# Filler matmuls in the fronts, raw scores in the dispatched rows, and an expert table loaded one stage earlier

### What does this kernel compute?

```python
x = x + 0.5 * L0_ffn(layernorm(x))     # 32 experts, 8 chosen per token, and a shared expert
x = x + L0_attn(layernorm(x))          # gated attention in chunks
x = x + 0.5 * L0_ffn(layernorm(x))
x = x + 0.5 * L1_ffn(layernorm(x))     # 8 experts, one chosen per token
x = x + L1_attn(layernorm(x))          # retention
x = x + 0.5 * L1_ffn(layernorm(x))

# L0_ffn
scores = sigmoid(x @ router.T)
_, idx = top_k(scores + bias, 8)
w = take_along_axis(scores, idx, 1)
w = w / (w.sum(-1) + 1e-20) * 2.5
routed = sum over the chosen experts, up to 256 tokens each, of
         w * (silu(min(g, 7)) * clip(u, -7, 7)) @ down[e].T
shared = (silu(x @ shared_gate.T) * (x @ shared_up.T)) @ shared_down.T

# L1_ffn
e = argmax(x @ router_w + router_b)
y = gelu((x + 0.1 * game_emb[e]) @ w1[e] + b1[e]) @ w2[e] + b2[e]
```

### What was edited?

Four things change. In routed stages the dispatched rows carry the raw scores; the bias is added on GpSimd, the sum of the chosen scores and its inverse are taken on VectorE beside the experts' steps 4 to 8, and the factor is applied when the sum tables are reloaded: by VectorE for the even table, in eight instructions per piece, and by ScalarE for the odd one, ahead of VectorE's addition. The table of experts becomes one tile of the program, loaded once in the second routed stage and scaled once. In all four fronts TensorE runs matmuls on constants (128 rows, 512 columns, bf16) into a bank that is not read. The diff, cut to its core:

```diff
+        self.filler_bf = self.sbuf("filler_bf", [P, BANK], BF16)
+    def load_experts(self, sp):
+        sp.dma_start(self.experts[:, :, 0:B2_AT], self.dram["L1_ffn_in"]).then_inc(self.experts_loaded, 16)
+        sp.dma_start(self.experts[:, :, B2_AT:W2_AT],
+                     self.dram["L1_ffn_b2"].broadcast_to([P, E1, H])).then_inc(self.experts_loaded, 16)
+        sp.dma_start(self.experts[:, :, W2_AT:], self.dram["L1_ffn_w2"]).then_inc(self.experts_loaded, 16)
...
 # routed_moe, sync
-                    sp.wait_ge(weights_ready, ONE + n + 1)
-                    sp.dma_start(rows_dram[:, piece(n), H:ROW], weights[:, piece(n), :]).then_inc(rows_stored, 16)
+                    sp.wait_ge(scores_ready, ONE + PIECE // GROUP * (n + 1))
+                    sp.dma_start(rows_dram[:, piece(n), H:ROW], scores[:, piece(n), :]).then_inc(rows_stored, 16)
...
                 if prepares:
                     m.signals[prepares].set_again(sp)
+                    sp.wait_ge(x_updated, ONE + 2)
+                    m.load_experts(sp)
 # routed_moe, vector
                 for n in range(PIECES):
-                    chained(nc.vector.tensor_tensor(biased[:], scores[:, at, :], bias[:].unsqueeze(1).broadcast_to(wide),
-                                                    ALU.add))
+                    dve.wait_ge(biased_ready, ONE + n + 1)
...
-                    chained(nc.vector.tensor_tensor(rest[:], picked[:, at, :], scores[:, at, :], ALU.mult))
-                    chained(nc.vector.tensor_reduce(total[:], rest[:], AX, ALU.add))
...
-                    nc.vector.scalar_tensor_tensor(weights[:, at, :], rest[:], 0.5 * ROUTED_SCALE,
-                                                   inverse[:].unsqueeze(2).broadcast_to(wide),
-                                                   ALU.mult, ALU.mult).then_inc(weights_ready, 1)
+                def add_scores(n):
+                    chained(nc.vector.tensor_tensor(rest[:], picked[:, piece(n), :], scores[:, piece(n), :], ALU.mult))
+                    chained(nc.vector.tensor_reduce(total[:, piece(n)], rest[:], AX, ALU.add))
+                def invert():
+                    chained(nc.vector.tensor_scalar(total[:], total[:], 1e-20, None, ALU.add))
+                    chained(nc.vector.reciprocal(factor[:], total[:]))
+                    nc.vector.tensor_scalar(factor[:], factor[:], 0.5 * ROUTED_SCALE, None, ALU.mult).then_inc(factors_ready, 1)
...
+                    if 4 <= n < 4 + PIECES:
+                        add_scores(n - 4)
+                    if n == 4 + PIECES:
+                        invert()
...
                     dve.wait_ge(reloaded[n], ONE + 16)
-                    nc.vector.tensor_tensor(m.x[:, piece(n), :], xn[:, piece(n), :], m.x[:, piece(n), :],
-                                            ALU.add).then_inc(x_updated, 1)
+                    for t in range(PIECE * n, PIECE * n + PIECE):
+                        last = nc.vector.scalar_tensor_tensor(m.x[:, t, :], xn[:, t, :], factor[:, t:t + 1], m.x[:, t, :],
+                                                              ALU.mult, ALU.add)
+                    last.then_inc(x_updated, 1)
...
-                    dve.wait_ge(reloaded_odd[n], ONE + 16)
+                    dve.wait_ge(odd_scaled, ONE + n + 1)
                     nc.vector.tensor_tensor(m.x[:, piece(n), :], odd_sums[:, piece(n), :], m.x[:, piece(n), :],
                                             ALU.add).then_inc(x_updated, 1)
 # routed_moe, scalar
+                act.wait_ge(factors_ready, ONE + 1)
+                for n in range(PIECES):
+                    act.wait_ge(reloaded_odd[n], ONE + 16)
+                    for t in range(PIECE * n, PIECE * n + PIECE):
+                        last = nc.scalar.activation(odd_sums[:, t, :], odd_sums[:, t, :], ACT.Copy, scale=factor[:, t:t + 1])
+                    last.then_inc(odd_scaled, 1)
 # routed_moe and top1_moe, tensor
+                def fill(count):
+                    for _ in range(count):
+                        nc.tensor.matmul(filler_bank, m.ones_bf[:], m.filler_bf[:], start=True, stop=True)
+                fill(8)
                 pe.wait_ge(small_loaded, ONE + SMALL)
...
                     transposed(i, i % 2)
+                    fill(2)
...
                 routed(GROUPS - 1, (GROUPS - 1) % 2)
+                fill(16)                     # 14 in top1_moe
...
 # routed_moe, gpsimd
+                def add_bias(n):
+                    pool.wait_ge(scores_ready, ONE + PIECE // GROUP * (n + 1))
+                    nc.gpsimd.tensor_tensor(biased[:, n % 2], scores[:, piece(n), :],
+                                            bias[:].unsqueeze(1).broadcast_to([P, PIECE, E0]), ALU.add).then_inc(biased_ready, 1)
...
 # top1_moe, sync
-                sp.dma_start(experts[:, :, 0:B2_AT], dram["L1_ffn_in"]).then_inc(experts_loaded, 16)
-                sp.dma_start(experts[:, :, B2_AT:W2_AT], dram["L1_ffn_b2"].broadcast_to([P, E1, H])).then_inc(experts_loaded, 16)
-                sp.dma_start(experts[:, :, W2_AT:], dram["L1_ffn_w2"]).then_inc(experts_loaded, 16)
 # top1_moe, tensor, behind the front
                 last.then_inc(ranks_summed, 1)
+                fill(1)
...
                 pe.wait_ge(ranks_ready, ONE + 1)
+                fill(2)
                 find(0)
...
                 last.then_inc(owner_summed, 1)
+                fill(2)
                 add_up(0)
                 find(1)
+                fill(3)
                 add_up(1)
```

More of the change, by code:

```diff
@@ L113 @@
         "xt_summed xt_ready logits_summed scores_ready route picked_ready chosen_ready chosen_shifted "
-        "weights_ready rows_stored counts_summed count_ready before_summed before_ready ranks_summed "
+        "biased_ready factors_ready odd_scaled rows_stored counts_summed count_ready before_summed before_ready ranks_summed "
         "ranks_ready reached_ready found_summed late_ready index_summed spare_ready slots gt_summed "
@@ L128 @@
     "top1_moe": (
-        "ln_stats_ready ln_step ln_root_ready small_loaded experts_loaded cleared emb_scaled xn_ready "
+        "ln_stats_ready ln_step ln_root_ready small_loaded cleared emb_scaled xn_ready "
         "xn_stored xt_summed xt_ready logits_summed route onehot_ready counts_summed totals_summed "
@@ L167, in __init__ @@
         self.zeros = self.sbuf("zeros", [P, 10 * P], F32)
+        self.experts_loaded = nc.alloc_semaphore("experts_loaded")
         self.signals = {kind: Signals(self, kind) for kind in ("routed_moe", "gated_attention")}
@@ L172, in __init__, with expert_table @@
         self.signals["retention"] = Signals(self, "retention", self.signals["routed_moe"].handles)
+    def expert_table(self):
+        self.experts = self.sbuf("experts", [P, E1, EXPERT_COLS], F32)
+    def load_experts(self, sp):
[3 more added lines that the diff above has]
+        sp.dma_start(self.experts[:, :, W2_AT:], self.dram["L1_ffn_w2"]).then_inc(self.experts_loaded, 16)
     def sbuf(self, name, shape, dtype, ctx=None):
@@ L331, in _ @@
             nc.vector.memset(m.ones_row8[:], 1.0).then_inc(derived, 1)
+            nc.vector.memset(m.filler_bf[:], 1.0).then_inc(derived, 1)
             dve.wait_ge(const_loaded, 16)
@@ L364, in routed_moe @@
         xn_t = s.sbuf("xn_t", [P, TOKENS])
-        scores, weights = (s.sbuf(n, [P, TILES, E0]) for n in ("scores", "weights"))
-        biased, rest = (s.sbuf(n, [P, PIECE, E0]) for n in ("biased", "rest"))
+        scores = s.sbuf("scores", [P, TILES, E0])
+        biased, rest = s.sbuf("biased", [P, 2, PIECE, E0]), s.sbuf("rest", [P, PIECE, E0])
         top = s.sbuf("top", [P, PIECE, TOPK])
-        total, inverse = (s.sbuf(n, [P, PIECE]) for n in ("total", "inverse"))
+        total, factor = (s.sbuf(n, [P, TILES]) for n in ("total", "factor"))
         picked = s.sbuf("picked", [P, TILES, E0], BF16)
@@ L391, in routed_moe @@
         (small_loaded, expert_loaded, tails_set, sum_cleared, xn_ready, xt_summed, xt_ready, logits_summed, scores_ready,
-         route, picked_ready, chosen_ready, chosen_shifted, weights_ready, rows_stored) = s.sems(
+         route, picked_ready, chosen_ready, chosen_shifted, biased_ready, factors_ready, odd_scaled, rows_stored) = s.sems(
             "small_loaded expert_loaded tails_set sum_cleared xn_ready xt_summed xt_ready logits_summed scores_ready "
-            "route picked_ready chosen_ready chosen_shifted weights_ready rows_stored")
+            "route picked_ready chosen_ready chosen_shifted biased_ready factors_ready odd_scaled rows_stored")
         (counts_summed, count_ready, before_summed, before_ready, ranks_summed, ranks_ready, reached_ready,
@@ L419, in routed_moe @@
         shared_bank = m.banks[:, 7, 0:UNIT * H]
+        filler_bank = m.banks[:, 4, :]
         dispatch = dram["dispatch0"]
@@ L492, in reach @@
                                             ALU.is_gt).then_inc(reached_ready, 1)
-                wide = [P, PIECE, E0]
```

(71 more changed lines are left out.)

### What did one profiled run look like?

One profiled execution on the slowest core, in us unless ns is written; L12 is line 12 of the kernel. 1 busy time (PEld: TensorE's weight loads), 2 busy tenths in 40 slices (PEclk: granted clock), 3 DMA queues, 4 the chain that ended last, 5 costly groups with the idle time before them and its releaser, 6 DMA issues. The chain is left out here.

```text
span 1173.4 us, 24381 instructions
## 1 busy us (share of the span) xinstructions
PE 794.3 (68%) x8708; PEld 636.3 (54%) x8708; DVE 569.5 (49%) x1809; ACT 350.6 (30%) x891; POOL 598.1 (51%) x586
## 2 busy tenths in 40 slices
PE   2556766724969999847366766606788729779982
PEld 2544655622536666637245655506688618758872
DVE  7734422127646666579444312245544256645532
ACT  2311221103943343233111211102355414225551
POOL 0378888860036666400578888830477600027771
PEclk9999997665979999876557976755799959759997
DMA  7953333362000000008833333376111130241125
GB/s 232 230 123 46 46 49 45 44 111 73 1 1 2 0 0 0 2 1 224 221 47 44 48 46 46 41 159 221 44 53 53 43 80 1 76 173 48 53 50 158
DMA packets 115842, 86.01 MB, mean 73 GB/s; under 512 B 17778, under 2 KB 106100, under 8 KB 115124
## 3 DMA queue, kind: packets, MB, share of 16 engines
q1 hardware_dynamic: 86196, 55.89, 17.2%
q0 software_dynamic: 29568, 29.12, 14.5%
HBM read 50.70 MB, written 34.28 MB: 72 GB/s over the span
## 5 line engine op out<-in xcount | busy, mean ns | idle before, releaser
L841 POOL DMA_INDIRECT sum<-s_y,s_index x128 | 205.0, 1602 | 39.0 <-issue 35.7
L1473 POOL DMA_INDIRECT s_xs<-normed,s_source x78 | 77.7, 996 | 186.8 <-DVE s_target L1561 163.7
L820 POOL DMA_INDIRECT s_got<-dispatch,s_index x128 | 127.3, 995 | 49.1 <-issue 35.7
L1487 POOL DMA_INDIRECT token_out<-s_y,s_target x78 | 77.6, 995 | 38.5 <-DVE s_y L1582 19.6
L572 DVE TENSOR_TENSOR s_y<-banks,s_weight 128x512 f32<-128x512 f32 x32 | 22.1, 691 | 153.1 <-POOLq L838 132.3
L1636 ACT ACTIVATE s_h_t<-banks,s_current 128x128 f32<-128x128 f32 x312 | 88.7, 374 | 4.6 <-PE banks L1734 4.0
L1748 PE MATMUL banks<-s_experts,s_h_t 128*128 x624 | 84.4, 278 | 2.7 <-DVE s_y L1582 2.7
L1734 PE MATMUL banks<-s_xs_t,s_current 128*128 128x128 f32 x624 | 84.3, 279 | 0.0
L1734 PEld LDWEIGHTS banks<-s_xs_t,s_current 128*128 128x128 f32 x624 | 80.9, 201 | 0.4
L1748 PEld LDWEIGHTS banks<-s_experts,s_h_t 128*128 128x128 f32 x624 | 75.8, 191 | 3.9 <-issue 3.4
L743 PE MATMUL banks<-s_gate_up,s_got_t 128*128 128x128 f32 x256 | 57.2, 393 | 22.0 <-ACT s_got_t L638 22.0
(11 more groups left out here) (276 smaller groups left out, 1821.9 us busy)
## 6 DMA issues: line engine op xcount, KB each, us to landing
sum<-zeros SPq DMA_DIRECT2D x4, 2048.0 KB, 13.1
s_experts<-in_L_ffn_in SPq DMA_DIRECT2D x2, 2068.0 KB, 9.7
s_gate_up<-in_L_ffn_gate_up SPq DMA_DIRECT2D x2, 2048.0 KB, 9.3
dispatch<-s_xn SPq DMA_DIRECT2D x8, 512.0 KB, 9.0
s_down<-in_L_ffn_down SPq DMA_DIRECT2D x4, 1024.0 KB, 11.2
s_xn<-sum SPq DMA_DIRECT2D x8, 512.0 KB, 6.2
s_xn_t<-sum SPq DMA_DIRECT2D x8, 512.0 KB, 6.9
normed<-s_xn SPq DMA_DIRECT2D x8, 512.0 KB, 3.8
```

What stands on the lines that cost most here:

```text
L820: pool.indirect_dma_start(got[:, step % RING, n % GROUP, :], None, dispatch, bass.IndirectOffsetOnAxis(ap=index[:, n:n + 1], axis=0)).then ...
L841: pool.indirect_dma_start(sums[expert % 2], bass.IndirectOffsetOnAxis(ap=index[:, c:c + 1], axis=0), y[:, step % 2, c % GROUP, :], None, c ...
L1473: pool.indirect_dma_start(xs[:, n % XRING, :], None, normed, bass.IndirectOffsetOnAxis(ap=source[:, n:n + 1], axis=0)).then_inc(gathered[n ...
L1487: pool.indirect_dma_start(dram["token_out"], bass.IndirectOffsetOnAxis(ap=target[:, n:n + 1], axis=0), y[:, n % RING, :], None).then_inc(r ...
```

### How fast was the old version?

| what | value |
|---|---|
| median of three runs | 1178.17 us |
| the profiled execution: time, span | 1175.21 us, 1173.4 us |
| busy: PE, VectorE, ScalarE, GpSimd | 68%, 49%, 30%, 51% |
| indirect scatter-add of a routed stage (L841), mean | 1602 ns, 128 of them |
| indirect gather of a routed stage (L820), mean | 995 ns, 128 of them |
| indirect gather, scatter of a one-expert stage (L1473, L1487), mean | 996 ns, 995 ns, 78 each |
| eight activations of 128x128 (L1636) at 1053.35 us | 2.17 us |
| start to start of two find matmuls (384 columns, bf16), at 1049.37 and 1049.69 us | 0.32 us |
| the same at 1056.19 and 1056.36 us | 0.17 us |
| wait of the first scatter of the last stage for y (L1487 at 1056.87 us) | 3.35 us |

### What did the forecast say?

GpSimd's indirect transfers were taken to set the length once begun, with TensorE at half clock ahead of them; 17 us from one-expert and 3 us from routed stages gave 1178 - 20 = 1158 us; predicted 1159 us, range 1145 to 1186.

### Did it help?

Run time stayed within half a per cent, down by 0.4%.

The changed kernel takes 1175.63 us (median of 20 executions, 1161.43 to 1180.82) against 1176.61 us before. The medians lie 1 us apart; the ratio of the averages is 0.996, 95% interval [0.9941, 0.998]. So the change bought 0.4% at most, and not the 1.6% that was forecast. The 20 times aren't spread evenly: 8 lie between 1161.4 and 1168.0 us, 12 between 1175.1 and 1180.8 us, and none between. Before, 20 executions lie between 1173.8 and 1179.7 us. The profiled execution (1177.93 us, span 1176.1 us) belongs to the longer group. The mean granted clock of an execution is 0.822 to 0.835 in the shorter group and 0.807 to 0.822 in the longer one.

What follows compares the result with a forecast made beforehand.

Steps and rivals of the forecast that it cites:

- a group with two fillers at full clock: Fronts of one-expert stages: four tiles with two fillers take about 1.7 us instead of 2.46, saving 8 x 0.75 = 6 us per front.
- strongest way to slower: All four fronts: fillers don't raise the clock, groups grow 0.85 us, closing fillers overrun; about 8 us lost each, 1208 us; slower 0.17.
- The one-expert stages: Two stages: 6 us saved in each front plus 2.5 us behind it, 8.5 us twice, 17 us in all.
- the 2.5 us behind it: One-expert stages, after the front: shorter finds and first hidden matmuls, and most of the first scatter's 3.35 us wait for y gone.
- The routed stages: Two stages: 4 us gained ahead of the gather, some 2.3 us per piece paid at the tail; net 1.5 us twice, 3 us.
- The early table: Table of experts loaded ahead: claimed to remove almost no wait.

### Why was the prediction wrong?

**What was right.** TensorE's half clock did pace the fronts of the one-expert stages: where the clock rose or held, their first gather came 28.0 to 29.2 us behind the stage's start, where it had come after 34.4 us. The forecast said about 1.7 us for a group with two fillers at full clock, and it measured 1.71 us; it said 0.85 us more per group for fillers at half clock, and it measured 3.31 - 2.46 = 0.85 us.

**The step that failed: the clock was taken to rise and stay up in all four fronts.** In the profiled execution it did in three. In the last front it fell from full to 0.50 at about 1012 us and stayed there for 24 us, with TensorE busy for 23.88 of 24.10 us. There the fillers cost about what the forecast's strongest way to slower (fillers that don't raise the clock) had priced at 8 us per front: with those of the last stage alone taken out, the stage went from 169.0 to 162.0 us and the kernel to 1169.42 us. That way was offered for all four fronts or none (and its 1208 us is 2 us short of four times 8 us); it came true in one front, in a part of the executions.

**The main cause of the measured outcome.** The last front's clock falls in some executions and holds in others. The changed kernel's 20 times form two groups with medians of 1163.65 us (8) and 1177.8 us (12); the distance of 14.2 us is that of a last stage with the clock down (169.0 us) and one with it held (155.3 us, in the run with sixteen leading fillers). So in 12 of 20 executions the last front gives back what the other fronts won, and the median hardly moves. One execution of the longer group has a trace by stage; for the other eleven the last front is inferred from this distance and from their mean granted clock, 0.807 to 0.822 against 0.822 to 0.835 in the shorter group. With sixteen instead of eight leading fillers in that stage, which leave no pause ahead of the transposes, four of four executions took 1163.2 to 1166.2 us, and in the one that was traced the clock held at 1.00 from the start of the stage to about 1031 us, behind all eight groups.

Why only that front: the others begin at half clock and rise from there. In the first one-expert stage the eight fillers last 3.19 us and reach the first transposes; in the routed stages they leave 0.95 and 1.11 us idle, until a load arrives, and the clock rises all the same. The last front begins at full clock behind retention, the fillers are through in 1.67 us, and TensorE idles for 1.60 us. Without fillers it idles for 5.42 us there, and in all three traces of that kind (the kernel before, and the changed kernel without the last stage's fillers and without any) the front ran at half clock: its first eight transposes took 2.18 us in each. After 1.60 us the clock fell in one trace and held in another (finished weights in the rows, the same eight fillers); with no pause it held. So the pause may open the way for a fall but doesn't force it. That closing it is what keeps the clock isn't shown, since sixteen fillers also mean more work ahead of the groups. The Trainium skill, "TensorE: Matmul & The Clock Gate", section "Part 1: The HAM clock gate", says that the number of matmuls that one kernel runs at the lower clock at its start varies from run to run. These executions vary too, but by a whole front late in the kernel: 8 and 12 of 20 lie on either side, 14.2 us apart.

**The one-expert stages, mis-sized.** Even in its shorter group the changed kernel gained 13.0 us (1176.61 to 1163.65 us) and not 20. The one-expert stages were to gain 8.5 us each, 6 in the front and 2.5 behind it. With finished weights in the rows and eight leading fillers they gained 160.32 - 154.05 = 6.3 us and 161.8 - 153.4 = 8.4 us; with raw scores and sixteen leading fillers in the last one, 160.32 - 154.44 = 5.9 us and 161.8 - 155.3 = 6.5 us. The front delivers its 6 us (5.2 to 6.4 us to the first gather in these two traces), but of the 2.5 us behind it only 0.2 to 1.9 us come. In the last stage that follows the clock again: where it held, the first scatter waited 1.68 us for y, and the gain was 1.9 us; where it fell at about 1031 us, the scatter waited 2.63 us, against 3.35 us before, and the gain was 0.5 us. In the changed kernel's own profile the first one-expert stage gained only 3.3 us, with 5.8 us in its front; what it loses behind isn't explained.

**The routed stages, wrong in sign.** They were to gain 1.5 us each: 4 ahead of the gather, less 2.3 at the end (1.7 by that sum). The gather came 2.4 us earlier, held by the transfer of the scores (6.81 us of wait), and the end grew by 3.4 us in the first and 2.9 us in the second stage, of which 2.55 us are the first piece's scaling on ScalarE. The stages became 1.6 and 0.5 us longer. With finished weights put back and fillers and table kept, they took 261.6 and 262.3 us, 1.2 us less in all and as long as before the change (261.3 and 261.7 us): fillers alone gained nothing in the routed stages. That kernel took 1160.25 us in its lower group, 3.4 us under the changed kernel's, though the kernel before was itself 1.15 us faster beside that run. Neither part moves the gather alone: it came at 34.7 us before, at 34.4 us with raw scores and no fillers, at 34.4 us with fillers and finished weights, and at 32.3 us with both. VectorE's 4.9 us per piece of eight tiles (27.38 to 32.28 us in the trace before) and TensorE's 2 x 2.46 us were the same pace, and both had to go.

**The fillers as a whole** are worth 1180.65 - 1164.23 = 16.4 us, from the changed kernel without any filler to the one with sixteen leading ones in the last stage. The early table wasn't tried alone. In the trace before, VectorE waits 0.9 us in all for the scaled table, and with the early table but without fillers the last stage took 162.0 us against 161.8 us before.

**Not explained by the change:** attention is 3.6 us shorter in the profile after. Its code is the same, and in the six profiles taken it lasts between 252.1 and 255.7 us. Its last part, 55.7 us before and 52.0 us after, runs at a mean granted clock of 0.79 before and 0.86 after.

### What carries over to other kernels?

Filler matmuls are a bet on the clock: read in the profile of each stretch whether it is up, and price the fillers at half clock too, where two of 512 columns cost 0.85 us per group here. Place the leading ones so that they reach the first real matmul even when the engine is already at full clock (here sixteen did, and four of four executions stayed in the shorter group); count them by time at that level, and time the kernel often enough to see two groups. Before moving work from a front to an end, check that another engine doesn't hold the front at the same pace, and that the moved work doesn't delay what the end waits for: here two engines kept the front at 4.9 us per piece, and the moved scaling added 2.55 us ahead of the first addition.

### What did the runs show of the hardware that was not expected?

- A front that is busy for 20.15 of 21.00 us can stay at half clock to its end, also with two fillers of 512 columns per group (23.88 of 24.10 us at 0.50), although the same mix rose to full clock in the other fronts. What decides between the two stays open; a pause of 1.60 us ahead of the front went with either outcome.
- The granted clock at the start of a trace isn't reliable: in the first front before the change the rows say 1.00, but four transposes and eight narrow matmuls take 1.09 and 1.75 us there as in the second routed front, where they say 0.52. The durations tell the level:

```profile
24.31 1.09 PE L663 MATMUL banks<-const,s_xn 128*128 128x128 f32 x4
25.20 1.75 PE L670 MATMUL banks<-s_router,s_xn_t 128*128 128x32 f32 x8
...
541.35 1.09 PE L663 MATMUL banks<-const,s_xn 128*128 128x128 f32 x4
542.24 1.75 PE L670 MATMUL banks<-s_router,s_xn_t 128*128 128x32 f32 x8
...
16.20:50.90 34.70, 23.47 (x139) 22.32 (x140) 31.34 (x175) 14.75 (x28) 3.65 (x5) 1.00 0.91 231
...
533.20:567.90 34.70, 23.44 (x138) 22.28 (x139) 31.33 (x175) 13.51 (x27) 3.66 (x5) 0.52 0.91 230
```
